# A recommendation tower: tables split in place, five first lookups in fp32, a third embedding buffer

## What was changed

Every table has a load buffer of its own, loaded from ScalarE's queue with no wait, and the low part is written over it. To split a table, ScalarE rounds its first eight chunks into PSUM and the whole table into `high`; VectorE subtracts the PSUM copy for these eight chunks, and `high` for the other two of a table of ten. Five of the nine tables (0, 1, 3, 5, 7 in the kernel's order) are looked up for pair 0 whole, in fp32, and split later, between one-hot tiles of pair 1. The side buffer and its copy are gone: there are three embedding buffers, one for first tiles and two that alternate for second tiles, and ScalarE writes each straight. In pair 0 lookups and transposes come in another order. The loops of ScalarE and VectorE are written out, and TensorE's loop takes two pairs at a time.

```diff
+FIRST = [("look", 0), ("look", 1), ("turn", 0), ("look", 2), ("turn", 1), ("look", 3), ("turn", 2), ("look", 4),
+         ("turn", 3), ("look", 5), ("turn", 4), ("look", 6), ("look", 7), ("look", 8)]
+WHOLE = [0, 1, 3, 5, 7]
+SPLIT = [k for k in range(NP) if k not in WHOLE]
+SPLIT_ORDER = SPLIT + WHOLE
+SPLIT_CH = 8
...
-        emb = [sb(f"emb{q}", [D, P, EMB]) for q in range(2)]
+        emb = [sb(f"emb{n}", [D, P, EMB]) for n in range(3)]
-        raw = [sb(f"raw{j}", [P, max(CHS), D]) for j in range(RAWS)]
         high = [sb(f"high{k}", [KR, CHS[k], D], F32R) for k in range(NP)]
+        with ExitStack() as loading:
+            raw = [loading.enter_context(nc.sbuf_tensor(f"raw{k}", [KR, CHS[k], D], F32)) for k in range(NP)]
         low = [sb(f"low{k}", [KR, CHS[k], D], F32R) for k in range(NP)]
-        side = sb("side", [D, NP, P])
+        psM = ctx.enter_context(nc.psum_tensor("psM", [P, 2, 4, P], F32))
+        split = psM[0:KR, :, :, :].rearrange("p h m j -> p (h m) j")
...
# SyncE: the table loads leave its queue
-            load_picks(0, 0, True)
-            load_table(0)
+            for k in range(HOTS):
+                load_picks(0, k, True)
...
# ScalarE
+            def load_table(k):
+                rows_of = tables[PICKED[k]].rearrange("(p c) d -> p c d", c=CHS[k])
+                for lo, hi in ((0, EVEN), (EVEN, KR)):
+                    act.dma_start(raw[k][lo:hi, :, :], rows_of[lo:hi]).then_inc(raw_loaded[k], 16)
+            def split_table(n):
+                k = SPLIT_ORDER[n]
+                if n > 0:
+                    act.wait_ge(low_ready, n)
+                act.wait_ge(raw_loaded[k], 32)
+                nc.scalar.copy(split.bitcast(F32R), raw[k][:, 0:SPLIT_CH, :]).then_inc(high_ready, 1)
+                nc.scalar.copy(high[k][:, :, :], raw[k][:, :, :]).then_inc(high_ready, 1)
...
-                nc.scalar.copy(emb[0][:, :, NR + g], psT[BANK[1, "look", g]][:, 0, :])
-                nc.scalar.copy(side[:, g, :], psT[BANK[1, "look", g]][:, 1, :]).then_inc(look_moved, 1)
+                nc.scalar.copy(emb_of(0, odd)[:, :, NR + g], bank[:, 0, :])
+                nc.scalar.copy(emb_of(1, odd)[:, :, NR + g], bank[:, 1, :]).then_inc(look_moved, 1)
...
# VectorE
-            def place(pair, fresh):
-                dve.wait_ge(look_moved, NP * pair + NP)
-                if not fresh:
-                    dve.wait_ge(gram_done, 2 * pair)
-                nc.vector.tensor_copy(emb[1][:, :, NR:NR + NP],
-                                      side[:, :, :].rearrange("d s b -> d b s")).then_inc(placed, 1)
+            def split_table(n):
+                k = SPLIT_ORDER[n]
+                dve.wait_ge(high_ready, 2 * (n + 1))
+                if k in WHOLE:
+                    dve.wait_ge(looked_up, k + 1)
+                if CHS[k] > SPLIT_CH:
+                    nc.vector.tensor_tensor(low[k][:, SPLIT_CH:CHS[k], :], raw[k][:, SPLIT_CH:CHS[k], :],
+                                            high[k][:, SPLIT_CH:CHS[k], :].bitcast(F32), ALU.subtract)
+                nc.vector.tensor_tensor(low[k][:, 0:SPLIT_CH, :], raw[k][:, 0:SPLIT_CH, :], split,
+                                        ALU.subtract).then_inc(low_ready, 1)
...
+            mark(0, 0, True)
+            mark(0, 1, True)
+            mark(0, 2, True)
+            split_table(0)
+            mark(0, 3, True)
+            mark(0, 4, True)
+            split_table(1)
+            mark(0, 5, True)
+            mark(0, 6, True)
+            split_table(2)
+            mark(0, 7, True)
+            mark(0, 8, True)
+            split_table(3)
+            split_table(4)
+            mark(1, 0, False)
+            split_table(5)
+            mark(1, 1, False)
+            mark(1, 2, False)
+            split_table(6)
+            mark(1, 3, False)
+            split_table(7)
+            mark(1, 4, False)
...
+            turn_gram(0, 0)
+            mark(1, 5, False)
+            split_table(8)
+            for k in range(6, NP):
+                mark(1, k, False)
+            turn_gram(0, 1)
...
# TensorE
+                if is_pair(pair, 0) and k in WHOLE:
+                    pe.wait_ge(raw_loaded[k], 32)
+                    parts = [(raw[k][:, c, :], hot[k % HOTS][:, c, :].bitcast(F32)) for c in range(CHS[k])]
...
-            with pe.Fori(1, PAIRS_OF_TILES - 1) as pair:
-                step(pair, 0, False, True)
-                step(pair, 1, False, True)
+            with pe.Fori(1, PAIRS_OF_TILES - 1, 2) as pair:
+                for odd in (1, 0):
+                    for q in range(2):
+                        step(pair + (1 - odd), odd, q, False, True)
```

More of the change, by code:

```diff
@@ L93 @@
 BANK = {x: n % TBANKS for n, x in enumerate(PASSAGE)}
+FIRST_BANK = {x: n % TBANKS for n, x in enumerate(FIRST)}
 GRAM_BANKS = 2
@@ L157, in build @@
         psR = ctx.enter_context(nc.psum_tensor("psR", [P, 512], F32))
-        psH1 = ctx.enter_context(nc.psum_tensor("psH1", [P, M1, P], F32))
-        psF = ctx.enter_context(nc.psum_tensor("psF", [P, 4, P], F32))
+        psM = ctx.enter_context(nc.psum_tensor("psM", [P, 2, 4, P], F32))
+        psH1 = psM[:, 0, :, :]
+        psF = psM[:, 1, :, :]
         psH2 = psF
+        split = psM[0:KR, :, :, :].rearrange("p h m j -> p (h m) j")
         psY = psF[0:1, KT, :]
         row_at = {ch: sum(c for c in row_i if c < ch) for ch in row_i}
-        w1d = raw[NP % RAWS][:, 0:2 * H1 // D, :].rearrange("d (s c) j -> d s (c j)", s=2)
+        w1d = gram[:, :, :].rearrange("p i j -> p (i j)")[:, 0:2 * H1].rearrange("d (s c) -> d s c", s=2)
         h1_whole = [psH1[:, m, :] for m in range(M1)]
@@ L183, in build @@
         gathered = [[sem(f"gathered{q}_{g}") for g in range(NG)] for q in range(2)]
-        raw_loaded = [sem(f"raw_loaded{j}") for j in range(RAWS)]
+        raw_loaded = [sem(f"raw_loaded{k}") for k in range(NP)]
         high_ready = sem("high_ready")
@@ L193, in build @@
         look_moved = sem("look_moved")
-        placed = sem("placed")
         gram_done = sem("gram_done")
@@ L224, in previous, with emb_of @@
             if is_pair(pair, 0):
-                history = [((1, "look", g), -1) if kind == "look" else ((0, "turn", g), 0)
-                           for kind, g in FIRST]
+                history = [((1, "look", g), -1, FIRST_BANK[kind, g]) if kind == "look" else
+                           ((0, "turn", g), 0, FIRST_BANK[kind, g]) for kind, g in FIRST]
                 if looks:
-                    history += [(y, 0) for y in PASSAGE if y[0] == 1]
+                    history += [(y, 0, BANK[y]) for y in PASSAGE if y[0] == 1]
             else:
[L230 to L235, removed]
+                history = [(y, pair - 1, BANK[y]) for y in PASSAGE]
+                history += [(y, pair, BANK[y]) for y in PASSAGE if looks or y[1] == "turn"]
+            at = max(n for n, (y, _, _) in enumerate(history) if y == x)
+            for y, which, bank in reversed(history[:at]):
+                if bank == history[at][2]:
                     return moved(which, y)
             return None
+        def emb_of(q, odd):
+            return emb[1 + odd] if q else emb[0]
         def before(pair, q):
@@ L340, in _, with move_look @@
         def _(act):
+            def load_table(k):
[9 more added lines that the diff above has]
+                nc.scalar.copy(high[k][:, :, :], raw[k][:, :, :]).then_inc(high_ready, 1)
             def emb_free(pair, q):
                 act.wait_ge(gram_done, 2 * pair + (q - 1))
-            def move_look(pair, g, fresh):
+            def move_look(pair, odd, g, fresh):
+                bank = psT[FIRST_BANK["look", g] if fresh else BANK[1, "look", g]]
                 act.wait_ge(looked_up, NP * pair + (g + 1))
@@ L351, in move_look, with move_turn @@
                     emb_free(pair, 0)
-                    act.wait_ge(placed, pair)
-                nc.scalar.copy(emb[0][:, :, NR + g], psT[BANK[1, "look", g]][:, 0, :])
-                nc.scalar.copy(side[:, g, :], psT[BANK[1, "look", g]][:, 1, :]).then_inc(look_moved, 1)
-            def move_turn(pair, q, g, fresh):
-                bank = psT[BANK[q, "turn", g]]
+                nc.scalar.copy(emb_of(0, odd)[:, :, NR + g], bank[:, 0, :])
+                nc.scalar.copy(emb_of(1, odd)[:, :, NR + g], bank[:, 1, :]).then_inc(look_moved, 1)
+            def move_turn(pair, odd, q, g, fresh):
+                bank = psT[FIRST_BANK["turn", g] if fresh and q == 0 else BANK[q, "turn", g]]
                 act.wait_ge(transposed, 2 * NG * pair + (NG * q + g + 1))
                 if not fresh:
-                    emb_free(pair, q)
+                    emb_free(pair, 0)
                 slots = GROUPS[g]
-                last = nc.scalar.copy(emb[q][:, :, slots[0]:slots[-1] + 1],
+                last = nc.scalar.copy(emb_of(q, odd)[:, :, slots[0]:slots[-1] + 1],
                                       bank[:, 0:len(slots), :].rearrange("d s b -> d b s"))
@@ L370, in move_turn, with fill @@
```

(144 more changed lines are left out.)

3 lines of the change are left out of this document (removed).

## The computation

```python
# dense [2048, 128], ids [2048, 26], tbl_f [1000 to 125000, 128], all fp32
e  = stack([tbl_f[ids[:, f]] for f in range(26)], axis=1)        # [2048, 26, 128]
sd = einsum('bfd,bd->bf', e, dense)
ss = einsum('bfd,bgd->bfg', e, e)
z  = concatenate([dense, sd, ss[:, iu, ju]], axis=1)             # pairs above the diagonal
h  = concatenate([z, dense], axis=1)                             # [2048, 607]
h  = maximum(h @ W_top1 + b_top1, 0)                             # 512
h  = maximum(h @ W_top2 + b_top2, 0)                             # 256
y  = h @ W_top3                                                  # [2048, 1]
```

## Baseline

| what | before |
|---|---|
| time, median of 3 | 386.54 us |
| the profiled execution | 386.7 us, span 384.9 us |
| TensorE matmul (PE) busy | 348.7 us, 91% of the span |
| VectorE (DVE) busy | 248.6 us, 65% |
| ScalarE (ACT) busy | 128.5 us, 33% |
| GpSimd (POOL) busy | 270.4 us, 70% |
| PE in 0 to 10, 10 to 20, 20 to 30, 30 to 40 us | 0.12, 7.98, 7.32, 5.94 us busy |
| PE in 40 to 50, 50 to 60, 60 to 70, 70 to 80 us | 6.98, 9.70, 9.30, 9.77 us busy |

### Its profile

How to read it: one execution, slowest core, us unless ns; L and a number is a source line. 1 busy time by engine, 2 the same in 40 slices (tenths; PEclk the granted TensorE clock), 3 DMA queues, 4 the chain that set the end, 5 groups by cost and what they waited for, 6 DMA issues and landing times.

```text
span 384.9 us, 15086 instructions
## 1 busy us (share of the span) xinstructions
PE 348.7 (91%) x6512; PEld 327.2 (85%) x6512; DVE 248.6 (65%) x141; ACT 128.5 (33%) x378; POOL 270.4 (70%) x280
## 2 busy tenths in 40 slices
PE   0866599997999999999999999999999999999977
PEld 0766599986999899988999889989999889998975
DVE  4999599366791688619892588809893489804330
ACT  2454132151331524223332424224332324324422
POOL 6887777777777777777777777777777777776000
PEclk9999989999899999999999999999999999999999
DMA  7999644324332243422343243422343233221000
GB/s 172 258 251 251 185 106 107 82 57 99 77 92 82 56 98 91 98 55 68 89 102 83 55 95 82 99 65 62 89 99 91 56 91 81 72 54 51 4 3 1
DMA packets 23958, 35.69 MB, mean 93 GB/s; under 512 B 6674, under 2 KB 18082, under 8 KB 23932
## 3 DMA queue, kind: packets, MB, share of 16 engines
q0 software_dynamic: 8704, 17.84, 19.1%
q1 hardware_dynamic: 15196, 17.47, 18.4%
q10 hardware_dynamic: 32, 0.01, 0.0%
HBM read 35.29 MB, written 0.01 MB: 92 GB/s over the span
## 4 chain that ended last, share of the span: by engine, by line
PE 79%; DVE 7%; DMA 6%; issue 6%; SPq 1%; ACT 1%; DVEq 0%
PE psT L547 32%; PE psG L586 13%; PE psH L618 12%; PE psT L558 8%; PE psF L631 7%; DVE hot L469 4%; PE psH L609 3%; DMA raw<-tbl 3%; DMA ids_here<-picks 3%; PE psF L639 2%; DVE low L511 1%; PE psF L599 1%; DVE gram L491 1%; ACT high L430 1%; PE psT L618 0%
## 5 line engine op out<-in xcount | busy, mean ns | idle before, releaser
L326 POOL DMA_INDIRECT rows<-tbl,idx x272 | 269.5, 991 | 83.7 <-issue 81.7
L469 DVE TENSOR_TENSOR hot<-ids_here,psR 125x2048 fp32r<-125x2048 int32 (+1 forms) x72 | 174.6, 2463 | 14.5 <-PE psT L547 9.9
L547 PE MATMUL psT<-hot,high 125*128 125x256 f32 x624 | 93.3, 294 | 19.7 <-DVE low L511 17.1
L491 DVE STREAM_TRANSPOSE gram<-psG 128x864 f32<-128x864 f32 (+1 forms) x32 | 43.1, 1431 | 105.1 <-PE psG L586 105.1
L547 PEld LDWEIGHTS psT<-hot,high 125*128 125x128 f32 x624 | 81.2, 194 | 23.6 <-issue 16.4
L547 PE MATMUL psT<-hot,low 125*128 125x256 f32 x624 | 87.6, 284 | 0.0
L547 PEld LDWEIGHTS psT<-hot,low 125*128 125x128 f32 x624 | 81.0, 191 | 0.0
L353 ACT COPY emb<-psT 128x128 f32<-128x128 f32 x72 | 29.5, 410 | 129.2 <-PE psT L547 129.2
L586 PE MATMUL psG<-emb 128*27 128x27 f32 x4096 | 54.0, 194 | 11.3 <-issue 7.0
L586 PEld LDWEIGHTS psG<-emb 128*27 128x27 f32 x4096 | 44.9, 104 | 20.9 <-issue 15.8
L363 ACT COPY emb<-psT 128x512 f32<-128x512 f32 (+1 forms) x80 | 43.5, 556 | 18.4 <-PE psT L558 18.4
(11 more groups left out here) (30 smaller groups left out, 100.0 us busy)
## 6 DMA issues: line engine op xcount, KB each, us to landing
ids_here<-picks SPq DMA_DIRECT2D x72, 128.0 KB
rows<-tbl,idx POOLq DMA_INDIRECT x272
raw<-tbl SPq DMA_DIRECT2D x6, 448.0 KB
raw<-tbl SPq DMA_DIRECT2D x3, 560.0 KB
rows<-dense SPq DMA_DIRECT2D x16, 64.0 KB
w1p<-w_pairs SPq DMA_DIRECT2D x1, 702.0 KB
raw<-w_dense SPq DMA_DIRECT2D x1, 512.0 KB, 7.7
w2s<-w SPq DMA_DIRECT2D x1, 512.0 KB
```

Of the source, the lines that this page charges most:

```text
L326: pool.indirect_dma_start(out=rows[q][:, s, :], out_offset=None, in_=tables[f], in_offset=bass.IndirectOffsetOnAxis(ap=idx[:, tile, f:f + ...
L469: nc.vector.tensor_tensor(hot[k % HOTS][:, 0:ch, :], ids_here[k % HOTS][0:KR, :].unsqueeze(1).broadcast_to([KR, ch, 2 * P]), psR[0:KR, row ...
L491: nc.vector.transpose(dst, src).then_inc(gram_turned, 1)
L547: last = nc.tensor.matmul(psT[BANK[1, "look", k]][:, 0:2, :], part[:, c, :], hot[k % HOTS][:, c, :], start=(m == 0), stop=(m == len(parts) ...
```

## On the chip

The kernel now needs 5.9% more time.

The changed kernel takes 412.25 us (median of 4 runs, 407.85 to 414.94) against 386.84 us for the kernel before: a ratio of 1.059, with a 95% interval of 1.054 to 1.065. It is slower, and the forecast was 382.8 us. The profiled execution took 407.85 us, with a span of 406.1 us against 384.9. Some executions, here those of 414.53 and 414.94 us, fall into a slower state; the ratios and intervals leave them out, the medians don't.

A forecast was written before the change was run, and what follows sets the result against it. VectorE was taken to set the pace in the first 80 us, TensorE afterwards. Regaining 1.5 + 3.3 + 3 us less 4, about 3.7 us of 386.5, gave 382.8 us, range 378.5 to 387.0.

The forecast's parts named there:

- in the steady loop I expect nothing beyond noise: Steady loop, after the first 80 us: the change was expected to alter the time by no more than noise.
- a TensorE that is 98% busy there: After the last lookup at 69.85 us: TensorE busy 39.30 of 40 us, so time won before is kept.
- lookups that cost what they did: Later pairs: their lookups were to cost the same as in the kernel before.
- a gain of 3.7 us was forecast: First 80 us, on VectorE: 1.5 + 3.3 + 3 regained, less 4, about 3.7 us, near 1% of 386.5.
- The premise that VectorE sets the pace there: First 80 us: VectorE sets the pace, busy without a gap from 60 to 70 us.
- That the one-hot tiles would wait 3 us less for ids: Start, VectorE: table loads leaving SyncE's queue remove some of the 4.2 us wait for ids, 3 in the sum.
- The 4 us given back for late low parts: Start: two roundings per table delay low parts about 1 us, the first awaits the third table; some 4 us lost.
- The fp32 lookups' own time on TensorE: Start: five fp32 lookups, 42 chunks at 0.48 us against 0.26, cost about 9 us more, fitting TensorE's idle time.
- That five of the nine subtractions move behind the one-hot tiles of pair 0: Start, VectorE: all nine subtractions stay, five move later; the move got no term in the sum.
- The copy out of the side buffer: Start, VectorE: removing the copy regains 1.5 us of work and 3.3 us of waiting.
- the strongest way to a slower kernel: Start: fp32 lookups, late tables and waiting one-hot buffers chain, pair 0 ends 3 us later, 389.5 us; slower overall 0.17.

## Looking back

### Why the prediction was wrong

**The main cause: TensorE's loop over two pairs.** The third embedding buffer alternates from pair to pair, so TensorE's loop takes two pairs in a pass. The longer pass alone, put into the kernel before with nothing else of the change, took it from 387.3 to 406.86 us. Taken away alone, by writing the loop out in the changed kernel, it brought the time from 412.25 down to 395.99 us, and the ratio to before from 1.059 to 1.021: about 15 of some 23 us by the ratios. With the table loads back on SyncE's queue, writing the loop out gave 21.9 us (416.45 to 394.58). So the loop's share is the larger one in every comparison, though not the same. At each of its two jumps back TensorE stands still for 4.2 to 4.5 us in the changed kernel, where the loop of one pair stands still for 0.2 to 0.5. Then it works at a lowered clock over the next 5 us, granted 0.56 after the first gap and 0.70 after the second, part of the time at its lower level (1.2 GHz against 2.4), so that 16 matmuls which take 1.95 us take 3.21 and 2.55. A pair with the jump takes 50.1 or 49.3 us instead of 44, in all 11.5 us of the profile.

The mechanism as the runs show it: the queue that brings instructions moved 0.31 MB before, 0.92 MB with the loop of two pairs and 0.84 MB written out. So the body of one pair seems to be brought once and run six times, and that of two pairs to be brought anew in each pass. Written out, nearly as much is brought, and there is no gap at those places. The amounts fit, as an estimate: 0.84 MB for eight pairs written out is 0.105 MB a pair, so 0.31 MB is three pairs (the first, the loop's body once, the last), and 0.92 MB is all eight and some more. That the body of one pair is brought once, and that the gap is the wait for the target of the jump, is inferred from these three amounts and from where the gaps lie; no row names it.

The profile's 6512 matmuls over eight pairs are 814 a pair, with as many weight loads 1628 instructions for the body of one pair, and 3256 for that of two.

The Trainium skill ("Runtime: NRT & Kernel Launch", section "Instruction fetch mechanics") gives TensorE room for 2048 instructions, and says that prefetch is purely sequential and that a taken branch to a target outside the current window of two pages waits until the target page is fetched. By the 2048, as an estimate, the body of one pair fits and that of two doesn't. The amounts above and the gaps of 0.2 to 0.5 us in the loop of one pair agree with that. They don't agree with the window if a page is one of the section's blocks of 256 instructions, for then one pair would not fit either; the runs decide. The price of the stall, 4.2 to 4.5 us and the clock after it, is from the runs alone.

**The step that failed first** was "in the steady loop I expect nothing beyond noise". The forecast went by a TensorE that is 98% busy there and by lookups that cost what they did, and left out that the body of TensorE's loop got longer. The edit that doubled it stood in the diff and got no term of the sum. What the runs showed in its place is two standstills of 4.45 and 4.23 us, each with a slower clock behind it, and about 15 us won back by writing the loop out.

**The start: a gain of 3.7 us was forecast, and it lost about 10.** (The forecast's own terms, 1.5 + 3.3 + 3 - 4, come to 3.8.) Pair 0's first dense layer starts at 82.6 us instead of 72.5. The premise that VectorE sets the pace there holds, and its work is nearly the same in both kernels: 18 one-hot tiles (43.7 and 43.8 us) and nine subtractions (11.8 and 12.2 us), all before the last lookup of pair 1. What grew is its waiting, for ids, for ScalarE's roundings and for the side buffer: 8.8 us before and 19.3 us after, 10.5 us more. The same sum follows the start in the variants. With the loop written out and the tables back on SyncE's queue VectorE waits 10.0 us more than before, and the first dense layer comes 9.9 us later; with half of the fp32 lookups' chunks left out as well, 7.0 and 7.9 us; with no fp32 lookups, in the old order, 2.8 and 2.7 us. The terms of the sum were wrong in this way:

- That the one-hot tiles would wait 3 us less for ids, as the table loads leave SyncE's queue, went the other way. With all nine tables sent at once from a second queue, VectorE waited 14.2 us for ids instead of 4.2. This is the term that was furthest off, but it doesn't hold the start alone: with the tables back on the old queue the wait for ids fell to 5.0 us, that for ScalarE's roundings rose to 15.5, and the time didn't fall (416.45 us).
- The 4 us given back for late low parts were about right in the changed kernel (the wait for roundings went from 1.3 to 5.1 us), and far too little once the ids came in time. ScalarE's next rounding stands in its program behind the move of an fp32 lookup's result: in the changed kernel's chain of waits a lookup of ten chunks runs 4.60 us from 41.32, the rounding ends at 48.5, and VectorE has stood still for 3.1 us.
- The fp32 lookups' own time on TensorE was priced well (0.48 us a chunk estimated, 0.46 measured, 4.60 us for ten). With half of their chunks left out TensorE was busy 14.8 us with them instead of 23.0, and the time stayed at 394.67 us against 394.58, so that time is not the main cost.
- That five of the nine subtractions move behind the one-hot tiles of pair 0 was priced at nothing. They moved between the one-hot tiles of pair 1, for which TensorE waits: from the first product of pair 0 to its first dense layer it took 33.2 us in the changed kernel and 29.0 before. Ahead of the first product, where they no longer stand, nothing was won for it, since VectorE waited there: that product starts at 49.3 us instead of 43.3.

With the fp32 lookups, their put-off subtractions and the new order removed together (the loop written out, the tables on the old queue), the kernel took 386.57 us against 394.58 with them. So these three together cost most of what the start lost; no run separates the put-off from the order.

**The copy out of the side buffer** was counted as 1.5 us of work and 3.3 us of waiting regained. With it gone, and the splits in the old order, VectorE waited 4.58 us for ids at that point, and its next one-hot tile started at 47.03 us instead of 45.03: the wait had hidden another one. The trace of the kernel before has it already: there the ids of this tile landed at 45.01 us, after a transfer of 10.52 us in the chain of waits, so the tile could not have started sooner without the copy. The forecast read that chain only from 64 us on. The kernel with the third buffer, the in-place split through PSUM, no fp32 lookups and no jump is level with the kernel before (1.002, interval 0.998 to 1.006), so these parts together bring no gain and no loss that can be measured.

As the strongest way to a slower kernel the forecast had named a late start, by 3 us, from fp32 lookups, late tables and one-hot buffers that wait for each other (389.5 us). The start did come late, by three times as much and in part through what was named, late transfers and slower lookups, by way of VectorE's waits for ids and roundings; the larger loss, the loop's, was not on the list.

### What to carry to other kernels

When an edit lengthens a loop's body, count the engine's instructions in one pass and look at how much the instruction queue moves: where it moves the body again in each pass, the jump back costs a standstill and then a stretch at the lower clock, and writing the loop out can be cheaper. Where one engine sets the pace, add up its waits and not only its work: here the work stayed the same, and the waits grew by as much as the start lost. A wait that an edit removes is regained only if the next thing in line was ready before; look for it in the trace.

### What the runs showed of the hardware that was not expected

- A jump back on TensorE came with a standstill of 0.19 to 0.47 us with a body of 1628 matmuls and weight loads by the records, and of 4.2 to 4.8 us with twice that, the same in three kernels.
- Such a gap costs more than itself: in the kernel before with the longer loop, two gaps of 4.27 and 4.24 us made their pairs 8.4 and 7.4 us longer. After the first, the granted clock was 0.55 over 6.6 us, and after the second 0.52 over 4.9 us.
- The start differs by about 3 us between profiles of kernels with the same instructions there (82.2 and 85.4 us to the first dense layer with the tables on SyncE's queue, 72.5 and 75.9 in the kernel before with either loop), so a gain of that size can't be read from one profile.
